# The first feed-forward stage in three token groups, with GpSimd multiplying two groups' activations

**Profile.** The page is one execution under the profiler, slowest core; times in us unless marked ns, Lnnn a source line. Parts: engine busy times, 40 slices in busy tenths (PEclk is TensorE's granted clock), DMA queues, the critical chain, the costliest instruction groups (busy, mean ns, idle before and its releaser), DMA issues. The chain is left out here.

```text
span 1966.2 us, 23839 instructions
## 1 busy us (share of the span) xinstructions
PE 1463.4 (74%) x8427; PEld 1150.1 (58%) x8427; DVE 1421.6 (72%) x2307; ACT 809.7 (41%) x1553; POOL 605.7 (31%) x410
## 2 busy tenths in 40 slices
PE   3897323479999946867768962887768889779797
PEld 3575102369998423434457952775357789567697
DVE  7586677898665589999755744787976477675666
ACT  5475220365553755555213531762233243333332
POOL 1500002122220039999506315236122141100320
PEclk9997555889999978898968986899889989878899
DMA  3511000111100211240047612002443010320110
GB/s 97 108 29 44 1 0 0 52 50 43 44 1 29 84 67 60 77 128 9 2 156 170 168 59 51 25 14 43 131 99 87 22 46 9 77 32 1 42 33 26
DMA packets 65313, 108.76 MB, mean 55 GB/s; under 512 B 34750, under 2 KB 43549, under 8 KB 63583
## 3 DMA queue, kind: packets, MB, share of 16 engines
q1 hardware_dynamic: 57218, 92.96, 16.1%
q0 software_dynamic: 6416, 9.29, 2.5%
q10 hardware_dynamic: 1562, 5.00, 0.8%
HBM read 83.82 MB, written 18.13 MB: 52 GB/s over the span
## 5 line engine op out<-in xcount | busy, mean ns | idle before, releaser
L2535 POOL TENSOR_TENSOR c_dbub<-c_dub,s_bcb 128x814 f32<-128x814 f32 x96 | 169.8, 1793 | 85.4 <-DVE c_dub L2604 72.6
L2580 PE MATMUL c_pc<-c_st,ident 128*128 128x407 f32 x384 | 158.9, 562 | 49.1 <-POOL c_st L2543 42.7
L2519 ACT ACTIVATE c_da<-s_deltab,s_ab 128x407 f32<-128x407 f32 x192 | 108.1, 595 | 119.1 <-DVE c_st L2630 101.4
L2580 PEld LDWEIGHTS c_pc<-c_st,ident 128*128 128x128 f32 x384 | 77.6, 210 | 127.8 <-POOL c_st L2543 58.6
L2626 DVE TENSOR_TENSOR_SCAN c_da<-c_da,c_dbub 128x814 f32<-128x814 f32 x60 | 110.6, 1843 | 0.0
L3315 DVE SCALAR_TENSOR_TENSOR dc_acc<-dc_pp,dc_cw,dc_acc 128x1311 f32<-128x1311 f32 x48 | 75.8, 1584 | 21.7 <-ACT dc_acc L3232 20.2
L2045 ACT ACTIVATE e_sg<-e_pu,e_b 128x444 f32<-128x444 f32 (+1 forms) x96 | 56.7, 591 | 80.2 <-PE e_pu L1971 74.7
L2126 DVE TENSOR_TENSOR e_sg<-e_sg,e_gate 128x444 f32<-128x444 f32 (+1 forms) x96 | 54.6, 570 | 48.1 <-ACT e_sg L2045 45.1
L1933 POOL TENSOR_TENSOR e_wlb<-e_wb,e_whb 128x1024 fp32r<-128x1024 f32 x16 | 42.2, 2659 | 126.0 <-ACT e_whb L2020 126.0
L2814 POOL DMA_INDIRECT me_xe<-m_xs,mt_rowsb x48 | 48.4, 1008 | 77.6 <-DVE mt_rowsb L2980 37.0
L2543 POOL TENSOR_TENSOR c_st<-c_st,s_bcb 128x814 f32<-128x814 f32 x36 | 68.9, 1914 | 4.8 <-DVE c_st L2623 4.8
(11 more groups left out here) (698 smaller groups left out, 4619.6 us busy)
## 6 DMA issues: line engine op xcount, KB each, us to landing
s_bcb<-s_bc SPq DMA_DIRECT2D x48, 407.0 KB, 3.9
m_wb<-in_m_w SPq DMA_DIRECT2D x16, 768.0 KB, 7.8
e_wb<-in_e_w SPq DMA_DIRECT2D x4, 2048.0 KB, 7.5
m_ys<-me_yb SPq DMA_DIRECT2D x16, 384.0 KB
d_z<-d_first ACTq DMA_DIRECT2D x11, 384.0 KB, 2.7
d_first<-d_z SPq DMA_DIRECT2D x11, 384.0 KB, 3.5
le_wb<-in_l_w_e SPq DMA_DIRECT2D x9, 384.0 KB, 3.1
de_wb<-in_d_w_e SPq DMA_DIRECT2D x8, 384.0 KB, 3.0
```

The lines of the kernel that those rows point to most:

```text
L2519: last = nc.scalar.activation(da[k % 2][:, c * CH:(c + 1) * CH], delta[:, t, c0 + c, :], ACT.Exp, scale=a[:, n, c0 + c:c0 + c + 1])
L2535: nc.gpsimd.tensor_tensor(wide(dbu[k % DB][:, :]), du[:, t, c0:c0 + HC, :], bc[n][:, 0:1, :].broadcast_to([P, HC, CH]), ALU.mult).then_inc ...
L2580: last = nc.tensor.matmul(pc[:, c, 0:CH], ident[:, :], st[k % YB][:, c * CH:(c + 1) * CH], start=False, stop=(n == N - 1), skip_group_chec ...
```

**Old kernel.**

- median of 3 runs: 1965.34 us
- the profiled execution: 1968.07 us, its span 1966.2 us
- granted TensorE clock, mean: 0.864 of full
- busy share of the span: TensorE 74%, VectorE 72%, ScalarE 41%, GpSimd 31%

**Computes.**

```python
def act_quant(x):
    scale = 127.0 / jnp.clip(jnp.max(jnp.abs(x), axis=-1, keepdims=True), 1e-05)
    return jnp.clip(jnp.round(x * scale), -128, 127) / scale
def weight_quant(w):
    scale = 1.0 / jnp.clip(jnp.mean(jnp.abs(w)), 1e-05)
    return jnp.clip(jnp.round(w * scale), -1, 1) / scale
```

**Modification.** The feed-forward stage becomes one block, whose semaphores need no arming (`fresh`). Work goes by units: 24 pairs of a token group and a hidden chunk, group by group (`UNITS`), 16 of four tiles and 8 of three.

- The rounded x is scaled back to its value on ScalarE (`weighed`), turned in float32, and split into a high and a low part in the type float32r (`xh`, `xl`), with three zero columns per image (40 columns in place of 37). TensorE then makes four products per unit (two halves of the channels, high and low) of 480 or 360 columns. The product that took the scale in at eviction is gone, and so is `hp`.
- The first tap is ScalarE's, from PSUM into `acc`; the other two are VectorE's, each reading PSUM shifted by a column. Four PSUM banks, four `acc` and four `ab` buffers rotate.
- ScalarE writes the absolute value of the silu into `ab` (`magnitude`), and VectorE needs one instruction for the maximum.
- A group's maxima are turned, reduced and made to scales during the next group's units 3 to 6; ScalarE copies the spread scale to SBUF at unit 4 (`bc`); GpSimd multiplies all eight chunks of groups 0 and 1 by it, in pieces of two chunks (L1141 of the changed kernel); VectorE rounds and clips a piece in each of the units 5 to 8 after (`whole`, `clipped`), and four tiles are projected out among the units of the last group. The last group's tiles are multiplied by VectorE from PSUM, tile by tile.
- w1 and w2 are divided by their mean on ScalarE instead of VectorE.

In the scan stage, `dg` and `du` of part 0 move to the end of the first block, `du` of parts 1 and 2 to steps 6 and 12 of the loop, and GpSimd's first inputs no longer wait for a `du`.

```diff
...
-            def widened(c, u):
...
-                    nc.vector.tensor_tensor(hp[u or 0][:, t * NB:(t + 1) * NB, 1:S + 1],
...
-                link2(nc.vector.scalar_tensor_tensor(amax[:, :], one, -1.0, amax[:, :], ALU.mult, ALU.max))
-                nc.vector.tensor_tensor(amax[:, :], one, amax[:, :], ALU.max).then_inc(s["f_amax"], 1)
...
+            def project(i):
+
+                g, c = UNITS[i]
+                lo, hi = GROUPS[g]
...
+                if i >= PB:
+                    pe.wait_ge(s["taps"], i - PB + 1)
+                dst = pp[i % PB][:, 0:width(g)]
+                for k in range(KC):
+                    w = w1q[:, k, c * P:(c + 1) * P]
+                    nc.tensor.matmul(dst, w, flat2(xl[:, k, lo * G:hi * G, :]), start=(k == 0), stop=False)
+                    last = nc.tensor.matmul(dst, w, flat2(xh[:, k, lo * G:hi * G, :]), start=False, stop=(k == KC - 1))
+                last.then_inc(s["mm"], 1)
...
+            for i, (g, c) in enumerate(UNITS):
+                project(i)
+                if g and c == 5:
+                    turn_maxima(g - 1)
+                if g and c == 6:
+                    spread(g - 1)
+                if g == NS - 1 and 4 <= c < 4 + 4:
+                    project_out(c - 4)
...
+            first_tap(0)
+            first_tap(1)
+            for i in range(NU):
+                silu(i)
+                magnitude(i)
+                if i + 2 < NU:
+                    first_tap(i + 2)
+                g, c = UNITS[i]
+                if g and c == 4:
+                    act.wait_ge(s["bc_mm"], g)
...
+                    nc.scalar.activation(bc[:, 0:(hi - lo) * TT], pb[:, 0:(hi - lo) * TT], ACT.Copy).then_inc(s["bc_in"], 1)
+                if i == 0:
+                    nc.scalar.activation(w2[:, :], w2[:, :], ACT.Copy, scale=wscale[:, 1:2]).then_inc(s["w2s"], 1)
...
+            for m in range(FIRST):
+                one, _ = part(m)
+                g = m // (FC // PIECE)
+                pool.wait_ge(s["bc_in"], g + 1)
+                pool.wait_ge(s["ab"], FC * (g + 1))
+                nc.gpsimd.tensor_tensor(one, one, bc[:, 0:one.shape[2]].unsqueeze(1).broadcast_to(list(one.shape)), ALU.mult
+                                        ).then_inc(s["scaled"], 1)
...
+                one = acc[i % RING][:, 0:run]
+                nc.vector.scalar_tensor_tensor(one, pp[i % PB][:, n:n + run], cw[:, c, n:n + 1], one, ALU.mult, ALU.add
+                                               ).then_inc(s["tap1" if n == 1 else "taps"], 1)
...
+                nc.vector.tensor_tensor(amax[:, tokens(g)], ab[i % AB][:, 0:(b - a) * TT], amax[:, tokens(g)], ALU.max
+                                        ).then_inc(s["amax"], 1)
...
+                dve.wait_ge(s["scaled"], m + 1)
+                nc.vector.tensor_scalar(one, one, ROUND, -ROUND, ALU.add, ALU.add).then_inc(s["whole"], 1)
...
+            for i, (g, c) in enumerate(UNITS):
+                n = i - FC - 5
+                m = n // FC * FC // PIECE + n % FC if n >= 0 and n % FC < FC // PIECE else None
+                tap(i, 1)
+                if i >= 2:
+                    largest(i - 2)
+                tap(i, 2)
+                if m is not None:
+                    whole(m)
+                    clipped(m)
+                if i == 3:
+                    dve.wait_ge(s["w2s"], 1)
+                    ternary(w2, w2q, "w2q")
+                if g and c == 3:
+                    scales(g - 1)
+                if g == NS - 1 and c >= 4:
+                    add(c - 4)
...
@@ -2458,7 +2616,11 @@
...
-                    nc.vector.scalar_tensor_tensor(df, df, 0.0, e[:, t, :], ALU.max, ALU.add)
+                    ins = nc.vector.scalar_tensor_tensor(df, df, 0.0, e[:, t, :], ALU.max, ALU.add)
+                    if t == 0:
+                        dve.wait_ge(sg["xc"], C)
+                        link(ins)
+                        nc.vector.tensor_tensor(du[:, t, :, :], delta[:, t, :, :], xc[:, t, :, :], ALU.mult)
...
-                    if k == 6:
-                        moved_in(2)
+                    if k in (6, 12):
+                        moved_in(k // 6)
...
```

More of the change, by code:

```diff
@@ L885, in stage_ffn0 @@
     FC = F // P
-    SP = S + 2
+    SP = S + 3
+    NS = len(GROUPS)
+    UNITS = [(g, c) for g in range(NS) for c in range(FC)]
+    NU = len(UNITS)
+    PB, RING, AB = 4, 4, 4
+    PIECE = 2
+    FIRST = (NS - 1) * FC // PIECE
     with ExitStack() as stack:
         sb, ps = bufs(nc, stack)
+        s = fresh(nc, stack, " ".join(f"f_{x}" for x in (
+            NORM_SEMS + " w1_in w2_in c_in ones wsum wtot scales w1s w2s w1q w2q half xq edge xh xl mm tap0 taps silu "
+            "ab amax mx_turned mx diag bc_mm tap1 scaled whole bc_in hq out_mm out").split()))
+        s = {k[2:]: v for k, v in s.items()}
         x = sb("f_x", [TT, NT, D])
@@ new lines, in stage_ffn0, with tokens, width, maxima @@
+        po = [ps(f"f_po{u}", [P, BANK]) for u in range(2)]
+        turned_at = pp + po
+        block = stack.enter_context(nc.Block())
+        def tokens(g):
+            a, b = GROUPS[g]
+            return slice(a * TT, b * TT)
+        def width(g):
+            a, b = GROUPS[g]
+            return (b - a) * G * SP
+        def maxima(i):
+            return i - i // FC
+        def part(m):
+            if m < FIRST:
+                g, n = divmod(m, FC // PIECE)
+                return act1[:, n * PIECE:(n + 1) * PIECE, tokens(g)], hq[:, n * PIECE:(n + 1) * PIECE, tokens(g)]
+            t = GROUPS[-1][0] + m - FIRST
+            return act1[:, :, t * TT:(t + 1) * TT], hq[:, :, t * TT:(t + 1) * TT]
@@ new lines, in silu, with magnitude @@
+            def silu(i):
+                g, c = UNITS[i]
+                act.wait_ge(s["taps"], i + 1)
+                own = acc[i % RING][:, 0:width(g)].rearrange("p (b j) -> p b j", j=SP)[:, :, 0:S]
+                nc.scalar.activation(act1[:, c, tokens(g)].rearrange("p (b j) -> p b j", j=S), own, ACT.Silu
+                                     ).then_inc(s["silu"], 1)
+            def magnitude(i):
+                g, c = UNITS[i]
+                act.wait_ge(s["silu"], i + 1)
+                a, b = GROUPS[g]
+                if c == 0:
+                    dst = amax[:, tokens(g)]
+                else:
+                    if i >= AB and maxima(i - AB):
+                        act.wait_ge(s["amax"], maxima(i - AB))
+                    dst = ab[i % AB][:, 0:(b - a) * TT]
+                nc.scalar.activation(dst, act1[:, c, tokens(g)], ACT.Abs).then_inc(s["ab"], 1)
@@ new lines, in clipped, with add @@
+            def clipped(m):
+                one, dst = part(m)
+                dve.wait_ge(s["whole"], m + 1)
+                nc.vector.tensor_scalar(dst, one, 127.0, -128.0, ALU.min, ALU.max).then_inc(s["hq"], 1)
+            def add(n):
+                dve.wait_ge(s["out_mm"], n + 1)
+                nc.vector.scalar_tensor_tensor(h[:, n, :], po[n % 2][0:TT, 0:D], hinv[:, n:n + 1], h[:, n, :], ALU.mult,
+                                               ALU.add).then_inc(s["out"], 1)
+            nc.vector.memset(ones[:, :], 1.0).then_inc(s["ones"], 1)
@@ L1033, in _ @@
+            norm_dve(nc, dve, s, link, h, x, small, 1e-5, True)
+            dve.wait_ge(s["x_dve"], NT - len(ACT_TILES))
+            for n, (a, b) in enumerate(HALVES):
+                dve.wait_ge(s["x_act"], sum(t < b for t in ACT_TILES))
+                last = nc.vector.tensor_reduce(mx[:, a:b], x[:, a:b, :], X, ALU.max, apply_absolute_value=True)
+            link(last)
             link(nc.vector.tensor_scalar(mx[:, :], mx[:, :], 1e-5, None, ALU.max))
@@ L1042, in _, with rounded @@
[L1042 to L1045 removed]
+            def rounded(a, b):
+                for t in range(a, b):
+                    last = nc.vector.tensor_scalar(x[:, t, :], x[:, t, :], sc[:, t:t + 1], ROUND, ALU.mult, ALU.add)
+                link(last)
+                link(nc.vector.tensor_scalar(x[:, a:b, :], x[:, a:b, :], -ROUND, 127.0, ALU.add, ALU.min))
+                nc.vector.tensor_scalar(x[:, a:b, :], x[:, a:b, :], -128.0, None, ALU.max).then_inc(s["half"], 1)
@@ new lines, in _ @@
+            for i in range(NU - 2, NU):
+                largest(i)
+            scales(NS - 1)
+            whole(FIRST - 1)
+            clipped(FIRST - 1)
+            for n in range(4, 8):
+                add(n)
+            last = range(FIRST, FIRST + NT - GROUPS[-1][0])
+            for m in last:
+                scaled(m)
+            for m in last:
+                whole(m)
+                if m > FIRST:
+                    clipped(m - 1)
+            clipped(last[-1])
+            for n in range(GROUPS[-1][0], NT):
+                add(n)
```

398 lines of the change are left out of this document (188 added, 210 removed).

**Effect.** The kernel now needs 2.3% less time.

The changed kernel takes 1919.53 us in the median (4 runs, 1918.09 to 1920.86) against 1964.82 before (4 runs); the ratio is 0.9766 with a 95% interval of 0.9746 to 0.9786. The forecast was 1922, in a range from 1908 to 1940. The profiled execution took 1920.01, its span 1918.1. Where the kernel before was run again beside the first four experiments, one of its thirteen executions was slow (2593.9 us at a granted clock of 0.549), and the median given for it there is that of the other twelve.

The account below looks back on a forecast made before the run. VectorE was taken to bound the feed-forward stage. Preparation 12.4, units and tail 26.2 and scan 4.6 sum to 43.2 us less, 1922 from the median 1965.34; own range 1913 to 1932, with the first two rivals 1908 to 1940.

Parts of the forecast that it names:

- lighter blocking: Rival for the units: GpSimd and VectorE alternate more kindly, only each first piece's wait remains, 10 us less; chance 0.17.
- a serial loop: Rival: units run one behind the other, 5.9 us wide and 4.7 narrow, giving 2009 us; chance 0.03.
- a bound by TensorE: Rival: TensorE at half clock binds the units, some 16 us more, giving 1938 us; chance 0.17.
- Preparation: Feed-forward stage up to the end of the first tap: 29.8 us against 42.2, 12.4 less.
- Costs of a unit: Feed-forward units: ScalarE's loop closes in 1.88 us for wide units, 1.58 for narrow; TensorE fits under 1.88.
- the second rival: TensorE at half clock binds: products of 480 columns at 0.8 us instead of 0.43, giving 1938 us; chance 0.17.
- Waiting for GpSimd: Among the units: VectorE stands 2.4 us per group, then is held by GpSimd's running pieces; 7.6 a group, 15 for two.
- That this part of the change costs more than it saves: GpSimd's multiplying in the units: the eight products on VectorE would cost 8.6 us against 15 of standing.
- Tail: Feed-forward stage after the units, to the last addition into h: 18.4 us.
- Four additions behind their products, 4.9: Tail step: four additions behind their products take 4.9 us, from a row with 3.70 us for four tiles.
- last product and addition 1.5: Last step of the feed-forward tail: the last product and addition take 1.5 us.
- The scan: Scan stage: first scan 7.9 us earlier, less 0.5 and 2.8 for moved products; net 4.6 less, bounds 2.6 and 6.1.

Follow-up runs that it names:

- the first four experiments: Feed-forward part alone, 1921.3 us; scan part alone on the kernel before, 1961.2; changed kernel with VectorE multiplying, 1917.0; changed kernel rounding one unit later, 1919.1.
- the two runs on it: Changed kernel with GpSimd's multiplications in halves, 1919.1 us; VectorE multiplying all pieces while GpSimd multiplies a scratch buffer nobody awaits, 1922.1 us.

**Why the prediction was right.**

**Total.** Forecast 43.2 us less, medians 45.3 less, the two stages in the profiles 42.0. That the sum fits so well is in part luck: the units were put too high by about as much as the tail was put too low. The lighter blocking (1911) did not come, nor a serial loop, nor a bound by TensorE.

**Preparation**, 12.4 forecast, 13.1 measured: the sum of its steps held to within 0.7.

**Costs of a unit** were right where a unit is free of other work: the silus of five wide units in a row start 7.52 us apart from first to last (230.90 to 238.42), 1.88 each. One table load stands in the stage, at the first silu. The fp32r products of 480 columns start 0.40 us apart at the lower clock (225.53, 225.93, 226.33; the granted clock is 0.50 there), not the 0.8 of the second rival, whose premise thereby falls; 0.43 was taken.

**Waiting for GpSimd**, 15 forecast, 13.2 measured: stands of 2.7 and 2.4 (2.4 forecast), roundings and clippings of 2.2 and 2.4 us. The mechanism is shown by the two runs on it: half as long GpSimd instructions halve what a rounding or a clipping loses, and the loss comes without any data to wait for. The rest of the units came out 2.5 lower (60.6 against 63.1; in which term is open), so that the units as a whole were put 4.3 too high.

**That this part of the change costs more than it saves** was said by the rows, and held: VectorE's own products make the stage 4.7 us shorter, 6.4 forecast (15 less 8.6). The rule of the Trainium skill (Perfetto Trace Analysis, Optimizing Scalar/DVE Operations) that such a move may not help has the right direction; here it did harm. The gain of the whole change comes from everything else in it.

**Tail**, 18.4 forecast, 22.1 measured: this step failed. "Four additions behind their products, 4.9" took 6.4, and "last product and addition 1.5" took 4.3. Both were priced with TensorE at the upper clock, from a row whose 32 products started 0.116 us apart although TensorE had waited 2.8 us before them. In the new tail it rests 3.3 and 5.1 us between short bursts, its 24 last products run at 0.50 of the full clock (1.2 GHz), 0.224 us apart, and VectorE waits for three tiles one after the other. The run with TensorE kept busy gives back 4.3. By luck the error nearly cancelled the one of the units.

**The scan**, 4.6 forecast with bounds 2.6 and 6.1, 2.5 measured, at the lower bound or just below it. The first scan came 7.9 earlier behind the start of its block, to the tenth as forecast; the first product cost 0.1 at the end of the first block (0.5 forecast), and the one product more in the loop 1.8 (2.8 forecast). What was missed is the next late one: the additions into h wait for TensorE, 1.4 to 1.8 us twice, because behind its pause it now stays at the lower clock for longer (the twenty rows ahead of the first group take 7.1 and 7.3 us in the two kernels without the scan part, 8.3 to 8.6 in the nine with it). Keeping it busy brought 4.6 back. Why the clock returns later there is open, and whether the kernel before would gain from the same products was not tried.

**What to carry to other kernels.**

A multiply moved to GpSimd is not free for VectorE: price it by the VectorE instructions that fall beside it, each of which waits for the rest of GpSimd's running instruction unless it reads one of two operands from PSUM, as the taps and products did here; then compare with VectorE doing it from PSUM. In a tail of short bursts take TensorE's products at the lower clock from the start, and try whether products that nobody reads pay for themselves. When a wait is taken out, look for the engine that had its slack from it.

**What was not expected of the hardware.**

- Four float32 products that nobody reads in each of two pauses of TensorE took 4.6 to 4.8 us out of a stretch of 343, and 46 fp32r products 4.3 us out of a tail of 22.
- The same code in an untouched stage varied by 5.7 us between profiled executions (349.4 to 355.1), with the granted clock of several of its stretches differing (0.90 before and 1.00 after in 20 us of it, for one); a difference of two totals of single executions here is worth less than a stage's.
- A piece of 888 columns took GpSimd 2.06 us in a row of four (8.25), near the 1.96 estimated; in halves of 444 the group took 9.97.
